# Reordered steps of four engines in the two 3x3 stages of a fused four-layer kernel

## The edit

In the second stage the power is issued one step sooner on GpSimd, the tables are written two steps later on VectorE (`gsums` and `gra` become rings of two), the normalization comes one step later and the evacuation two steps later on ScalarE; on TensorE the group matmul stands between the conv and the mix, and the mix comes one step later. The stores of the upper channels and of the mix come three and four steps later. In the first stage ScalarE's evacuation comes one step later, so behind the next tile's quantization.

```diff
...
         xin = sb("xin", [P, 4, TS_, PIX])
         x1 = sb("x1", [P, 8, TS_, PIX])
         xms = sb("xms", [P, 2, TS_, PIX])
-        gsums = sb("gsums", [P, BS_, 3])
-        gsq, gmsq, gve, gra = (sb(n, [P, BS_]) for n in ("gsq", "gmsq", "gve", "gra"))
+        gsums = sb("gsums", [P, 2, BS_, 3])
+        gra = sb("gra", [P, 2, BS_])
+        gsq, gmsq, gve = (sb(n, [P, BS_]) for n in ("gsq", "gmsq", "gve"))
         pooled = sb("pooled", [P, NB])
         hid = sb("hid", [17, NB])
         wres = [a.rearrange("p a b c -> p (a b c)")[:, 0:TAPS * P].rearrange("p (t o) -> p t o", t=TAPS)
...
                 if live(q, NT):
                     sp.wait_ge(s["s_x1"], q + 1)
                     sp.dma_start(x1_dram[0:PD, bass.ds(q * TS_, TS_), :], x1[0:PD, (j - 4) % 8]).then_inc(x1_st[(j - 4) % 8], 16)
-                q = t - 9
+                q = t - 13
                 if live(q, NT) and j % 2 == 0:
-                    r = (j - 9) // 2 % 2
-                    sp.wait_ge(s["s_mixev"], i * 4 + (j - 9) // 2 + 1)
+                    r = (j - 13) // 2 % 2
+                    sp.wait_ge(s["s_mixev"], i * 4 + (j - 13) // 2 + 1)
                     for h in range(2):
                         sp.dma_start(xm_ob[:, bass.ds((q - 1 + h) * TS_, TS_), :], xms[h * PD:(h + 1) * PD, r]).then_inc(xm_st[r], 16)
-                q = t - 8
+                q = t - 11
                 if live(q, NT):
                     sp.wait_ge(s["s_g1"], 2 * q + 2)
-                    sp.dma_start(x1_dram[PD:P, bass.ds(q * TS_, TS_), :], normed[PD:P, (j - 8) % 4]).then_inc(xh_st[(j - 8) % 4], 16)
+                    sp.dma_start(x1_dram[PD:P, bass.ds(q * TS_, TS_), :], normed[PD:P, (j - 11) % 4]).then_inc(xh_st[(j - 11) % 4], 16)
                 if isinstance(t, int) and t == NT:
                     sp.wait_ge(s["s_u2"], band_free)
                     load_band(sp, 0, 0)
                     sp.dma_start(gx, d["gpos"].rearrange("p a b -> p (a b)")).then_inc(s["s_gld"], 16)
                     sp.dma_start(gminus, d["gneg"]).then_inc(s["s_gld"], 16)
 
-            pipeline(sp, NT, U2, 16, 9, step)
+            pipeline(sp, NT, U2, 16, 13, step)
 
 
         @block.gpsimd
...
                         n = j % 4 * TS_ + b
                         pool.tensor_scalar(xin[:, k, b, :], xin[:, k, b, :], ab1[:, j // 4, 0, n:n + 1], ab1[:, j // 4, 1, n:n + 1],
                                            ALU.mult, ALU.add).then_inc(s["s_xr"], 1)
-                if j % 2 and live(t - 5, NT):
-                    b = i * 4 + (j - 5) // 2
+                if j % 2 == 0 and live(t - 4, NT):
+                    b = i * 4 + (j - 4) // 2
                     pool.wait_ge(s["s_grc"], 4 * b + 4)
-                    wait(pool, s["s_coef"], 2 * b)
+                    wait(pool, s["s_coef"], 2 * (b - 1))
                     settled(pool)
-                    pool.tensor_tensor(gra[:], gve[:], neghalf[:, 0:BS_], ALU.pow).then_inc(s["s_pow"], 1)
-
-            pipeline(pool, NT, U2, 16, 5, step)
+                    pool.tensor_tensor(gra[:, (j - 4) // 2 % 2], gve[:], neghalf[:, 0:BS_], ALU.pow).then_inc(s["s_pow"], 1)
+
+            pipeline(pool, NT, U2, 16, 4, step)
 
 
         @block.scalar
...
                         nc.scalar.activation(hu8[:, j % 4, b, :], X[:, bass.ds(t * TS_ + b, 1), :].rearrange("p a b -> p (a b)"),
                                              ACT.Relu, bias=b1[:, bass.ds(t * TS_ + b, 1)],
                                              scale=a1[:, bass.ds(t * TS_ + b, 1)]).then_inc(s["s_u1"], 1)
-                q = t - 2
-                if live(q, NT) and j == 2:
+                q = t - 3
+                if live(q, NT) and j == 3:
                     act.wait_ge(s["s_conv1"], q + 1)
                     settled(act)
                     nc.scalar.activation(X[:, bass.ds(q * TS_, TS_), :], bank[:, 0, :].rearrange("p (b q) -> p b q", b=TS_),
                                          ACT.Copy).then_inc(s["s_keep"][0], 1)
 
-            pipeline(act, NT, 4, 8, 2, step)
+            pipeline(act, NT, 4, 8, 3, step)
 
 
             act.wait_ge(s["s_coef2"], 1)
...
                     settled(act)
                     nc.scalar.activation(hu8[:, j % 4], X[:, bass.ds(t * TS_, TS_), :], ACT.Relu,
                                          bias=col[:, 8:9], scale=col[:, 7:8]).then_inc(s["s_u2"], 1)
-                q, r = t - 6, (j - 6) % 4
+                q, r = t - 7, (j - 7) % 4
                 if live(q, NT):
-                    act.wait_ge(s["s_coef"], 2 * (i * 4 + (j - 6) // 2) + 2)
+                    act.wait_ge(s["s_coef"], 2 * (i * 4 + (j - 7) // 2) + 2)
                     if live(q - 4, NT):
-                        act.wait_ge(s["s_mix"], i * 4 + (j - 10) // 2 + 1)
-                        act.wait_ge(xh_st[r], 16 * used_before(i, j, U2, 6, 4))
+                        act.wait_ge(s["s_mix"], i * 4 + (j - 11) // 2 + 1)
+                        act.wait_ge(xh_st[r], 16 * used_before(i, j, U2, 7, 4))
                     settled(act)
                     for b in range(TS_):
-                        nc.scalar.activation(normed[:, r, b, :], x1[:, (j - 6) % 8, b, :], ACT.Identity,
+                        nc.scalar.activation(normed[:, r, b, :], x1[:, (j - 7) % 8, b, :], ACT.Identity,
                                              bias=shift[:, bass.ds(q * TS_ + b, 1)],
                                              scale=scale_[:, bass.ds(q * TS_ + b, 1)]).then_inc(s["s_g1"], 1)
-                q = t - 7
+                q = t - 9
                 if live(q, NT) and j % 2 == 0:
-                    b, r = i * 4 + (j - 7) // 2, (j - 7) // 2 % 2
+                    b, r = i * 4 + (j - 9) // 2, (j - 9) // 2 % 2
                     act.wait_ge(s["s_mix"], b + 1)
-                    wait(act, xm_st[r], 32 * (i * 2 + (j - 7) // 4))
+                    wait(act, xm_st[r], 32 * (i * 2 + (j - 9) // 4))
                     nc.scalar.activation(xms[:, r].rearrange("p a b -> p (a b)"), bank[:, 4 + r, :], ACT.Copy).then_inc(s["s_mixev"], 1)
 
-            pipeline(act, NT, U2, 16, 7, step)
+            pipeline(act, NT, U2, 16, 9, step)
 
             act.wait_ge(s["s_hid"], 1)
             act.wait_ge(s["s_one"], 1)
...
                     pe.wait_ge(s["s_h2"], t + 1)
                     wait(pe, s["s_x1"], t - 1)
                     conv(pe, bank[:, j % 2, :].rearrange("p (b q) -> p b q", b=TS_), hbf[:, j % 4], 1, residual, rest2, s["s_conv2"])
-                q = t - 6
-                if live(q, NT):
-                    odd, b, r = j % 2, i * 4 + (j - 6) // 2, (j - 6) // 2 % 2
-                    pe.wait_ge(s["s_g1"], 2 * q + 2)
-                    if not odd:
-                        wait(pe, s["s_mixev"], b - 1)
-                    settled(pe)
-                    ins = nc.tensor.matmul(bank[:, 4 + r, :].rearrange("p (a b) -> p a b", a=TS_), mixw[:, odd, :], normed[:, (j - 6) % 4],
-                                           start=not odd, stop=bool(odd))
-                    if odd:
-                        ins.then_inc(s["s_mix"], 1)
                 if j % 2 == 0 and live(t - 2, NT):
                     b = i * 4 + (j - 2) // 2
                     pe.wait_ge(s["s_st"], b + 1)
                     wait(pe, s["s_grc"], 4 * b)
                     nc.tensor.matmul(bank[:, 7, 0:6 * BS_], group[:], st1[:, bass.ds(b * BS_, BS_), :].rearrange("p b n -> p (b n)"),
                                      start=True, stop=True).then_inc(s["s_grp"], 1)
-
-            pipeline(pe, NT, U2, 16, 6, step)
+                q = t - 7
+                if live(q, NT):
+                    odd, b, r = (j - 7) % 2, i * 4 + (j - 7) // 2, (j - 7) // 2 % 2
+                    pe.wait_ge(s["s_g1"], 2 * q + 2)
+                    if not odd:
+                        wait(pe, s["s_mixev"], b - 1)
+                    settled(pe)
+                    ins = nc.tensor.matmul(bank[:, 4 + r, :].rearrange("p (a b) -> p a b", a=TS_), mixw[:, odd, :], normed[:, (j - 7) % 4],
+                                           start=not odd, stop=bool(odd))
+                    if odd:
+                        ins.then_inc(s["s_mix"], 1)
+
+            pipeline(pe, NT, U2, 16, 7, step)
 
             pe.wait_ge(s["s_pooled"], 3)
             nc.tensor.matmul(bank[0:16, 6, 0:NB], w1t[:], pooled[0:PD, :], start=True, stop=True).then_inc(s["s_hid"], 1)
...
                     wait(dve, s["s_g1"], 2 * (q - 7))
                     V.scalar_tensor_tensor(x1[:, (j - 1) % 8].rearrange("p a b -> p (a b)"), bank[:, (j - 1) % 2, :], 1.0 / QA ** 2,
                                            xin[:, (j - 1) % 4].rearrange("p a b -> p (a b)"), ALU.mult, ALU.add).then_inc(s["s_x1"], 1)
-                if j % 2 == 0 and live(t - 4, NT):
-                    b = b0_ + (j - 4) // 2
+                if j % 2 == 0 and live(t - 6, NT):
+                    b, r = b0_ + (j - 6) // 2, (j - 6) // 2 % 2
                     dve.wait_ge(s["s_pow"], b + 1)
```

(16 more changed lines are left out.)

## What the kernel has to compute

```python
# layer 0
h = _act_quant(_bn(g, gamma1, beta1));   out = _conv3x3(h, wq1)      # wq1: pattern of 5 taps
out = _act_quant(_bn(out, gamma2, beta2)); out = _conv3x3(out, wq2)  # wq2: pattern of 5 taps
x = x + (out + g)                        # g = _gn(x), 32 groups of 4 channels
# layer 1, its head
g = _gn(x)
x1, x2 = g[:, :64], g[:, 64:]
x1 = einsum('bchw,oc->bohw', x1, lk_channel)   # the 1x1 mix
```

## Where the time went without the edit

| | before |
|---|---|
| median of 3 runs | 1775.12 us (1773.78 to 1776.25) |
| the profiled execution, time / span | 1774.27 us / 1772.4 us |
| TensorE matmul busy | 1469.4 us (83%) |
| VectorE busy | 1340.0 us (76%) |
| ScalarE busy | 1132.0 us (64%) |
| GpSimd busy | 577.6 us (33%) |
| mean granted clock of TensorE | 0.94 |

### One profiled run, no edit

One profiled execution on the slowest core, in us unless ns is written; L12 is line 12 of the kernel. 1 busy time (PEld: TensorE's weight loads), 2 busy tenths in 40 slices (PEclk: granted clock), 3 DMA queues, 4 the chain that ended last, 5 costly groups with the idle time before them and its releaser, 6 DMA issues.

```text
span 1772.4 us, 32521 instructions
## 1 busy us (share of the span) xinstructions
PE 1469.4 (83%) x9230; PEld 1116.8 (63%) x9230; DVE 1340.0 (76%) x2939; ACT 1132.0 (64%) x2443; POOL 577.6 (33%) x668
## 2 busy tenths in 40 slices
PE   0287565556569994899999999999999999999994
PEld 0132222222249882688888888888888888888883
DVE  6787543344449992589899898898998988989985
ACT  5486334333357662677777777777777777777763
POOL 4244534443412310223323333333333333333321
PEclk9998878787879996899999999999999999999997
DMA  9400444444556772101311212213113122131122
GB/s 310 129 0 9 141 129 121 124 130 119 150 202 167 185 171 48 47 27 37 72 36 36 70 36 52 54 36 71 36 36 71 36 44 62 36 71 36 36 48 36
DMA packets 113330, 144.09 MB, mean 81 GB/s; under 512 B 8817, under 2 KB 99441, under 8 KB 112002
## 3 DMA queue, kind: packets, MB, share of 16 engines
q1 hardware_dynamic: 88066, 118.34, 20.8%
q0 software_dynamic: 25216, 25.17, 10.4%
HBM read 76.37 MB, written 67.11 MB: 81 GB/s over the span
## 4 chain that ended last, share of the span: by engine, by line
PE 36%; DVE 25%; issue 12%; POOL 6%; ACT 6%; DMA 2%; DVEq 1%; POOLq 0%; ACTq 0%; SPq 0%
PE bank L1164 10%; PE bank L1230 4%; PE bank L1210 3%; DVE X L926 3%; POOL whi L996 3%; PE bank L500 3%; ACT X L1037 3%; PE bank L548 2%; PE bank L1179 2%; DVE X L1378 2%; PE bank L810 2%; DVE X L1362 2%; DVE X L1350 2%; PE bank L1189 2%; PE bank L1193 2%
## 5 line engine op out<-in xcount | busy, mean ns | idle before, releaser
L1164 PE MATMUL bank<-X 128*128 128x240 f16 (+1 forms) x5184 | 619.0, 273 | 4.2 <-ACT X L1027 3.5
L1164 PEld LDWEIGHTS bank<-X 128*128 128x128 f16 x5184 | 508.7, 99 | 77.3 <-issue 3.7
L1002 POOL TENSOR_TENSOR X<-X 128x512 f16<-128x512 f32 x96 | 139.8, 1471 | 305.5 <-ACT X L1027 305.5
L500 PE MATMUL bank<-hbf,whi 128*128 128x480 bf16 (+2 forms) x640 | 191.0, 443 | 30.4 <-POOL hbf L375 18.7
L1037 ACT ACTIVATE X<-bank,X 128x256 f32<-128x256 f32 x256 | 117.7, 471 | 93.1 <-DVE X L1290 93.1
L500 PEld LDWEIGHTS bank<-hbf,whi 128*128 128x128 bf16 x640 | 70.4, 117 | 149.1 <-issue 88.3
L1290 DVE TENSOR_REDUCE X<-bank 128x2 f32<-128x512 f32 x128 | 85.4, 684 | 62.1 <-PE bank L1210 62.1
L723 DVE SCALAR_TENSOR_TENSOR tab<-gsums,gra 128x4 f32 (+1 forms) x32 | 14.7, 459 | 148.9 <-POOL gra L401 148.9
L1230 PE MATMUL bank<-X 128*128 128x256 f32 x512 | 125.0, 388 | 1.0 <-ACT X L1053 1.0
L469 ACT ACTIVATE wbuf<-x,tab 128x256 f32<-128x256 f32 x128 | 69.3, 590 | 86.9 <-DVE tab L724 81.4
L1045 ACT ACTIVATE X<-X 128x256 f32<-128x256 f32 x256 | 109.2, 505 | 19.6 <-DVE X L1297 19.6
(11 more groups left out here) (225 smaller groups left out, 3243.7 us busy)
## 6 DMA issues: line engine op xcount, KB each, us to landing
X<-in_x SPq DMA_DIRECT2D x32, 512.0 KB, 8.9
xin<-in_x SPq DMA_DIRECT2D x64, 256.0 KB, 2.7
xin<-x_scratch SPq DMA_DIRECT2D x32, 512.0 KB, 5.0
out<-x SPq DMA_DIRECT2D x32, 512.0 KB, 4.2
out<-wbuf POOLq DMA_DIRECT2D x32, 512.0 KB, 6.2
X<-in_band SPq DMA_DIRECT2D x8, 1536.0 KB, 9.7
x_scratch<-x SPq DMA_DIRECT2D x64, 128.0 KB, 2.5
x_scratch<-wbuf SPq DMA_DIRECT2D x64, 128.0 KB, 2.3
```

Source lines behind the costliest of these rows:

```text
L500: ins = nc.tensor.matmul(o[:, :, yo, xo], w[:, n, tap, :], r[:, :, yi, xi], start=opens, stop=closes and tap == which[-1], skip_group_chec ...
L1002: pool.tensor_tensor(vlo[:, r, n].rearrange("p k e x -> p (k e x)"), vf[:, n].rearrange("p k e x -> p (k e x)"), vhi[:, r, n].rearrange("p ...
L1164: ins = nc.tensor.matmul(o[:, :, xo], w[:, 3 * g + tap, m, :], v[:, r, pair, :, e, xi], start=(part == 0 and tap == 1 and e == 0), stop=(p ...
```

## A guess before measuring

The prediction took the second 3x3 stage to be bound by a loop of waits, 10.21 us a pair, falling to 6.0: 134 us saved, less about 4 for drain, plus 5 from the first stage, giving 1640 us, range 1618 to 1684.

## On the chip

Change in run time: -7.9%.

| | before | after |
|---|---|---|
| median of 4 runs | 1774.45 us (1772.86 to 1776.25) | 1635.51 us (1631.98 to 1636.93) |
| the profiled execution's span | 1772.4 us | 1632.8 us |
| second stage, first tables to last | 184.3 to 490.8 us | 171.6 to 344.2 us |
| per pair of tiles (31 intervals) | 9.89 us | 5.57 us |
| mean granted clock of TensorE | 0.94 | 0.968 |

The ratio is 0.9214, with a 95% interval of 0.9196 to 0.9232: faster by 138.9 us.

The account below looks back on a forecast made before the run.

Parts of the forecast that it names:

- one loop of waits through all engines: Second 3x3 stage: no engine binds; a loop of waits through all engines is paid once per pair, 10.21 us.
- cuts it in two places: Second stage: the change opens the loop at VectorE's tables (4.94 us wait) and at TensorE's group matmul with mix and evacuation.
- late mix and evacuation as the second: Second stage: mix and evacuation are old when asked for, so ScalarE's 3.67 us wait for the evacuation goes.
- moves behind a conv: Second stage, TensorE: the group matmul, for which TensorE idled 4.68 us, was said to get a conv ahead of it.
- The power's step: Second stage, GpSimd: power precedes the odd tile's clip; with tables' power two steps older, VectorE's 4.94 us wait should vanish.
- the occupancy of 6.0 us a pair: Second stage: with waits gone, TensorE's busy time, 23.59 us in 3.92 pairs, sets the pace at 6.0 us per pair.
- The saving of 134 us: Second stage: 32 pairs at 4.2 us less each, 134 us saved.
- the first stage, 5 us predicted: First 3x3 stage: ScalarE's 0.88 us wait per 5.37 us goes, others bind near 5.0; 16 x 0.35 = 5 us saved.
- the drain, 4 us predicted: End of the second stage: a longer drain costs about 4 us of the saving.
- The way to the other side: Second stage: late upper-channel store holds up the normalization reusing its buffer; 11 us per pair, 1800 us; slower 0.03.

## Looking back

### Why the prediction was right

The prediction read the second stage as one loop of waits through all engines (10.21 us a pair: tables, statistics, group matmul, conv, mix, evacuation, ReLU, clip, scalings, power, and tables again), said that the change opens it, put 6.0 us of occupancy per pair in its place, and came to 1640 us. Measured were 1635.51 us. The mechanism was right in kind: the loop was there and its waits went. Of its steps one failed and four sizes were off, and that the sum came within 5 us is in part luck. It added up 134 - 4 + 5 = 135 us, and the traces have 132.8 - 8.0 + 13.8, with 1.0 us elsewhere.

**The main cause is the reordering of power and tables.** VectorE wrote the tables of a pair right behind the power of the same pair, and GpSimd issued that power behind the clip of a tile that ScalarE quantized only after the evacuation. With power and tables moved and nothing else, the kernel took 1657.3 us instead of 1775.2: 117.9 of the 138.9 us. All three large waits went with it: the tables' for the power (148.9 us before, down to 1.0), the group matmul's (153.2, down to 3.9) and the evacuation's (115.2, down to 2.8), though group matmul and evacuation had not been touched. What a part is worth depends on what is there already, as both parts shorten the same loop: if the first stage's 15.2 us add, power and tables on top of the other half are worth 68 us (138.9 - 55.6 - 15.2), still the larger part.

**The step that failed: that the change "cuts it in two places", with late mix and evacuation as the second.** Normalization, mix, evacuation and group matmul moved alone, with the tables as before, gave 1719.6 us, 55.6 less, and the trace still has a loop of 7.88 us a pair with the evacuation waiting 84.0 us in all: the group matmul in its new place stands ahead of the mix, and so ties the mix to statistics that come behind the tables (read from the rows, not tested by a run). The prediction had it that the group matmul "moves behind a conv"; it stood behind that conv already, and the diff only moves it ahead of the mix. That half takes one conv out of the loop, and does not open it. On top of power and tables it is worth about 6 us (138.9 less 117.9 and the first stage's 15.2): a pair went from 5.99 to 5.57 us, 13 us over 31 pairs, and part was given back behind the last tables (17.1 us to the last evacuation, then 20.0). The place of the group matmul by itself is worth nothing that can be measured: put back behind the mix, 1637.2 against 1635.5 us.

**The power's step counted, as the prediction said.** With the tables two steps later but the power in its old place the kernel took 1689.3 us, 32 us more than with both. VectorE then waited 59.8 us at the variance, whose buffer the old power had not yet read.

**Mis-sized: the occupancy of 6.0 us a pair.** It was TensorE's busy time in 40 us of the trace before, 23.59 us in 3.92 pairs. After the change TensorE is busy 32.72 us in 40 us, at 5.57 us a pair 4.6 us per pair, and its granted clock is 0.91 to 1.00 in such stretches instead of 0.72 to 0.83. A busy time taken partly at the lower level of the clock is no floor. The prediction named this and left 6.0 standing. The saving of 134 us still came out (132.8 between the marks), by luck, as the start was mis-sized too: the one pair that the prediction read took 10.21 us, but the mean of all is 9.89. So 32 x 4.2 = 134 stands beside 31 x 4.32 = 134.

The Trainium skill, page "TensorE: Matmul & The Clock Gate", Part 1, says of this clock that "the default state is throttled, and activity releases the throttle". The trace agrees as far as it goes: before the change the five matmuls of a conv took 2.20 us behind an idle time of 4.68 us and 1.19 us as the next conv of the same pair, and in the denser stage after it 51 of 54 such convs from 180 to 340 us took 1.2 to 1.5 us.

**Mis-sized: the first stage, 5 us predicted, 13.8 us in the trace, 15.2 us when changed alone.** The wait of 0.88 us in each 5.37 us of four tiles was read rightly, but then the other engines were taken to bind near 5.0 us. They don't: the pace of four tiles is 4.45 us (ScalarE's evacuations from 80.1 to 146.9 us, 15 intervals), with ScalarE busy 40.00 of 40 us. The whole wait was won.

**Mis-sized: the drain, 4 us predicted, 8.0 measured.** Behind the last tables the normalization waits 13.3 us for a store of upper channels, where it waited 5.3 us before: the difference is the 8.0 us. That store is issued at 340.3 us, just behind the loads for the next stage (338.1 to 339.3 us), and lands 14.5 us later, while the transfers run at a share of 0.89 and 333 GB/s. That these loads are what held it up was not tested.

**The way to the other side** was a late store of the upper channels that holds up the normalization. It exists: 24.7 us in 13 waits within the stage, none over 2.6 us, and the 13.3 us behind it. It did not become a loop of 11 us.

Open are two things. How much of the 132.8 us is the clock's was not settled: a conv and a mix at the higher level are 1.3 us shorter (2.20 to 1.19, 1.30 to 1.02 us), over 31 pairs 40 us, an estimate, if all of it were in the loop. Eight matmuls whose result nobody reads, put into TensorE's idle time in each pair of the kernel before, were meant to show it, gave 7.2 us, and left the conv at 2.20 us. And what binds the 5.57 us a pair now was not tried; TensorE, VectorE, ScalarE and GpSimd all have idle time, the normalization waits in turn for the tables (28.7 us) and for that store (24.7), and the group matmul for the statistics.

### What to carry to other kernels

When every engine is half idle, follow one wait backwards through the engines' orders until it comes back to itself, add up the steps, and compare with the time per iteration: here 10.2 us of loop against 6.0 us of the busiest engine. Move first the operation that asks for the youngest result, with a buffer more, and check the others for the same tie: large waits in one loop are one wait, and a second cut may still leave a shorter loop. Take an engine's busy time as the floor of the new pace only at the clock that it will then have.

### What the runs showed of the hardware

The granted clock of TensorE did not go by its busy share alone. Eight fillers per pair raised TensorE's busy time from 22.71 to 28.78 us in the window of 280 to 320 us, but the granted clock only from 0.83 to 0.84 (over seven such windows from 0.79 to 0.85, with 23.6 and 29.3 us busy), and the conv behind an idle time of 2.85 us took the same 2.20 us as behind 4.68 us. With power and tables moved alone TensorE was busy the same 29.4 us in 40 (180 to 340 us), but without a gap over 1.4 us from 190 us on, and its granted clock was 0.96. In the kernel after, with gaps of 0.9 us and less from 180 to 340 us, 51 of 54 convs took 1.2 to 1.5 us, three 2.2 to 2.3, at a clock of 0.91 to 1.00.

The same transfers at 1.7 times the rate hardly landed later: `xin` took 2.7 us to land before and 2.8 us after (median), while the stage's rate went from 128 to 213 GB/s and the share of the DMA engines from 0.44 to 0.77. In the drain it was otherwise: with the share at 0.98 (346 to 350 us) a store of 128 KB took 14.5 us to land, against a median of 2.3.
